# A graph layer with a routed FFN: the first W2 block one step earlier, routing's last stage one step earlier, and another PSUM bank for the last W2 block

**Profile.** How to read it: one execution, slowest core, us unless ns; L and a number is a source line. 1 busy time by engine, 2 the same in 40 slices (tenths; PEclk the granted TensorE clock), 3 DMA queues, 4 the chain that set the end, 5 groups by cost and what they waited for, 6 DMA issues and landing times.

```text
span 1590.9 us, 50021 instructions
## 1 busy us (share of the span) xinstructions
PE 1535.5 (97%) x14511; PEld 1332.9 (84%) x14511; DVE 1002.6 (63%) x3594; ACT 995.2 (63%) x2205; POOL 844.5 (53%) x796
## 2 busy tenths in 40 slices
PE   5679999999999999999999999999999999999995
PEld 2358888888888888888888888888888888888884
DVE  6876667667676666766666666676676666543332
ACT  7776666666666666666666666666666666455552
POOL 2635665655555566565555556666555555532222
PEclk9899999999999999999999999999999999999998
DMA  8855655566655566665555567565655645532322
GB/s 297 274 148 105 116 116 113 112 110 112 100 115 99 110 119 113 116 113 110 108 103 112 99 113 119 110 119 105 117 103 109 109 92 101 103 56 42 43 39 25
DMA packets 335463, 175.96 MB, mean 111 GB/s; under 512 B 248496, under 2 KB 324848, under 8 KB 335088
## 3 DMA queue, kind: packets, MB, share of 16 engines
q1 hardware_dynamic: 274560, 86.75, 28.7%
q0 software_dynamic: 50160, 69.24, 24.2%
q10 hardware_dynamic: 10496, 16.78, 3.1%
HBM read 35.93 MB, written 87.60 MB: 78 GB/s over the span
## 4 chain that ended last, share of the span: by engine, by line
PE 92%; DVE 2%; DMA 2%; issue 2%; ACT 1%; POOL 0%; POOLq 0%; SPq 0%; DVEq 0%; ACTq 0%
PE ps_all L983 44%; PE psy L1117 43%; PE psa L983 2%; DMA out<-res,tok 1%; PE ps_all L1032 1%; PE psl L983 1%; DMA w_bytes<-in_L_ffn_W 0%; ACT w_bytes L513 0%; PE pss L1043 0%; DMA records<-rec,dest 0%; PE pss L1038 0%; ACT xta L551 0%; DVE amax L967 0%; POOL records L453 0%; DMA xt<-records 0%
## 5 line engine op out<-in xcount | busy, mean ns | idle before, releaser
L983 PE MATMUL ps_all<-xt,w_bytes 128*128 128x256 f16 (+1 forms) x6816 | 735.6, 265 | 3.7 <-DMA xt<-records 3.5
L476 POOL DMA_INDIRECT out<-res,tok x263 | 424.3, 1613 | 579.8 <-DVE res L928 468.7
L1117 PE MATMUL psy<-w_bytes,hidden 128*128 x6312 | 711.1, 273 | 1.2 <-DVE res L917 1.1
L983 PEld LDWEIGHTS ps_all<-xt,w_bytes 128*128 x6816 | 638.5, 98 | 81.7 <-issue 6.5
L1117 PEld LDWEIGHTS psy<-w_bytes,hidden 128*128 128x128 f16 x6312 | 609.3, 98 | 75.6 <-issue 1.7
L942 DVE SCALAR_TENSOR_TENSOR hidden<-h,hidden 128x512 f16<-128x512 f32 x528 | 341.8, 689 | 444.5 <-ACT hidden L601 443.5
L587 ACT ACTIVATE h<-ps_all,b_col 128x256 f32<-128x256 f32 (+1 forms) x1136 | 432.3, 459 | 234.9 <-PE ps_all L983 171.0
L453 POOL DMA_INDIRECT records<-rec,dest x256 | 269.3, 1052 | 99.9 <-issue 78.6
L601 ACT ACTIVATE hidden<-h 128x512 f16<-128x512 f32 x528 | 306.3, 641 | 0.0
L555 ACT ACTIVATE shift<-amax,gb_col 128x1 f32<-128x1 f32 x128 | 37.7, 294 | 176.3 <-DVE amax L967 176.3
L445 POOL TENSOR_SCALAR var_eps<-mv 128x1 f32<-128x1 f32 x128 | 120.0, 938 | 49.3 <-DVE mv L641 49.0
(11 more groups left out here) (138 smaller groups left out, 755.7 us busy)
## 6 DMA issues: line engine op xcount, KB each, us to landing
xin<-in_x SPq DMA_DIRECT2D x64, 256.0 KB, 3.5
out<-xin SPq DMA_DIRECT2D x128, 128.0 KB, 2.3
w_bytes<-in_L_ffn_W ACTq DMA_DIRECT2D x14, 1024.0 KB, 6.1
out<-res,tok POOLq DMA_INDIRECT x263
records<-rec,dest POOLq DMA_INDIRECT x256, 2.8
xt<-records SPq DMA_TRANSPOSE x142, 4.1
hidden<-in_L_ffn_W ACTq DMA_DIRECT2D x2, 1024.0 KB, 6.1
meta<-records SPq DMA_DIRECT2D x121, 9.0 KB, 3.3
```

What stands on the lines that cost most here:

```text
L476: pool.indirect_dma_start(out=out, out_offset=bass.IndirectOffsetOnAxis(ap=tok[:, st.slot(off, 8), h:h + 1], axis=0), in_=res[:, slot, h, ...
L983: ins = pe.matmul(psum, a, b, start=n == 0, stop=n == len(parts) - 1)
L1117: ins = pe.matmul(psy[:, h, :], hidden[:, slot, k, c * SLOTS + h * P:c * SLOTS + (h + 1) * P], mats[h % len(mats)][kw], start=c == 0 and n ...
```

**Old kernel.**

| what | value |
|---|---|
| time, median of 3 (lowest, highest) | 1592.63 us (1590.62, 1594.18) |
| profiled execution: its time, its span | 1592.63 us, 1590.9 us |
| TensorE busy | 1535.5 us, 97% |
| VectorE, ScalarE, GpSimd busy | 1002.6, 995.2, 844.5 us |
| chain that ended last | PE 92%, DVE 2%, DMA 2%, issue 2%, ACT 1% |
| TensorE's waits in all for `psy` to be emptied (L917) | 1.1 us, once, before the last W2 block |
| that wait: eviction ended, W2 block began | 1572.48, 1572.61 us |
| indirect DMAs to the output after 1565 us | 5, begun 4.5 us apart |

**Task.**

```python
x = x + gnn(layernorm(x))          # A = adj @ x per graph; max over the features, plus a bias, relu
x = x + moe(layernorm(x))
# moe, N = 16384 tokens, D = 256, DFF = 1024, E = 8 experts, K = 2, cap = 5120
logits = xf @ Wr + br; probs = softmax(logits); topk_p, topk_i = top_k(probs, 2)
topk_w = topk_p / (sum(topk_p) + 1e-9)
pos  = place of each (token, choice) in its expert's queue;  keep = pos < cap
w_k  = where(keep, topk_w, 0);  w_norm = w_k / (sum over the token of w_k + 1e-9)
h    = gelu(expert_in @ W1 + b1);  expert_out = h @ W2 + b2
y[token] += expert_out[slot] * w_norm
```

**Patch.** The W2 block of tile 0 is issued in step 16, behind its own W1 block, and no longer in step 17; those of the other tiles stay in their steps. Routing's last stage (`route_rest`) is issued at the end of the step t % 4 == 0, right behind the places and the count of full tiles; before, it stood in the step after, between the second and the third piece of `hidden`. The last W2 block sums in `psa`, the bank of the graph product, waits for the last read of that (`amax_done`) and no longer for `y_read`, and VectorE empties it from there.

```diff
+        def y_bank(tile):
+
+            return psa[:].rearrange("p (h d) -> p h d", h=2) if tile == NF - 1 else psy
...
                 if part == 0 and st.at(GROUP, GRAPHS):
                     softmax(st, GROUP)
-                if part == 1 and st.at(GROUP + 1, GRAPHS):
-                    route_rest(st, GROUP + 1)
-
             def routing(st):
...
                     full_tiles(Chain(st, GROUP, TOP + SOFT + PLACE))
+                    route_rest(st, GROUP)
                 if part == 1 and st.at(GROUP + 1, GRAPHS):
...
-                        ins = dve.scalar_tensor_tensor(res[:, slot, h:h + n], psy[:, h:h + n], 1 / (HS * WS),
+                        ins = dve.scalar_tensor_tensor(res[:, slot, h:h + n], y_bank(st.t - off)[:, h:h + n], 1 / (HS * WS),
...
+            def down_block(tile):
+
+                slot = tile % 2
+                if tile == 0:
+                    pe.wait_ge(w_lo, 2 * E)
+                    pe.wait_ge(w_lo_act, 2 * E)
+                elif tile == NF - 1:
+                    pe.wait_ge(amax_done, GRAPHS)
+                else:
+                    pe.wait_ge(y_read, tile)
+                for c in range(FC):
+                    if c % 2 == 0:
+                        pe.wait_ge(h_done, FC // 2 * tile + c // 2 + 1)
+                    halves = halves_of(tile)
+                    mats = [[w_block(e, 2 + k, c * D, D)
+                             for k in range(2)] for e in experts[tile]]
+                    for n, (k, kw) in enumerate(((0, 0), (1, 0), (0, 1))):
+                        for h in range(halves):
+                            ins = pe.matmul(y_bank(tile)[:, h, :],
+                                            hidden[:, slot, k, c * SLOTS + h * P:c * SLOTS + (h + 1) * P],
+                                            mats[h % len(mats)][kw],
+                                            start=c == 0 and n == 0 and h == 0, stop=c == FC - 1 and n == 2 and h == halves - 1)
+                ins.then_inc(y_psum, 1)
...
-                off = LAG + 1
-                if st.at(off, NF):
-                    slot = st.slot(off, 2)
-                    if st.t == off:
-                        pe.wait_ge(w_lo, 2 * E)
-                        pe.wait_ge(w_lo_act, 2 * E)
-                    if st.later(off, 1):
-                        pe.wait_ge(y_read, st.val(off))
...
-                    ins.then_inc(y_psum, 1)
+                if st.t == LAG:
+                    down_block(0)
+                if st.at(LAG + 2, NF - 1):
+                    down_block(st.t - LAG - 1)
```

**After the run.** Run time went up by 0.98%.

The changed kernel takes 1608.03 us (1607.72 to 1609.43) beside 1592.86 us before: ratio 1.0098, 95% interval 1.0084 to 1.0112, about 15 us slower. Its profiled execution has a span of 1606.3 us, before 1590.9 us.

A forecast was written before the change was run, and what follows sets the result against it. TensorE was taken to bound the kernel where the change acts. From 1592.6 us, plus 11 for steady waits, plus 1 for the weight stage, minus 0.5 for the start, gave about 1604 us, range 1595 to 1616.

The forecast's parts named there:

- Slack against shift: Steady stage: W2 eviction starts 2.34 us later against slack 2.18 and 1.70 us; TensorE waits in 28 groups, about 11 us.
- the small figure: Lower end of TensorE's forecast wait per group in the steady stage, 0.29 us (upper end 0.77); most groups expected near it.
- Early first W2 block: Start of the kernel: first hidden piece is ready only at 105.9 us, so the 3.46 us gap stays; gain 0 to 1 us.
- Weight stage: Weight stage: later normalising delays ScalarE by about 1 us in each of three groups, partly absorbed; plus 1 us.
- The last block's own bank: End of the kernel: removes a 1.1 us wait, but five serial scatters of the last tiles end the kernel; gains nothing.
- The strongest rival: Second W1 block at full rate after filled gap, steady slack covers move: up to 5 us, 1588; faster 0.07, same 0.17.
- only the eviction matters: Steady stage: normalising, statistics and eviction all start 2.34 us later; TensorE's loss was counted from the eviction's slack alone.

**Why the prediction was right in sign and short in size.**

**Main cause.** Moving routing's last stage to the end of the step before put it ahead of the W2 bank's eviction in VectorE's queue, and that eviction frees the one bank that the next W2 block sums into. The trace after the change has 27 such waits, 12.9 us in all, each in the step behind the one in which routing takes the rows' places and counts the full tiles, and the W2 blocks fall back in 27 stairs from 0.98 to 15.42 us. With only this move made, the kernel took 1608.26 us (ratio 1.0099); with only this move undone, 1593.07 us (1.0002).

**Slack against shift: the mechanism as forecast, the size too small.** The prediction set the length of the stage, 2.34 us, against a slack of 1.7 to 2.2 us between eviction and W2 block, and expected 0.29 to 0.77 us a group, most of them small: 11 us. The measured stair is 0.39 to 0.79 us, but 1.22 us in the first group, 0.53 us on average, 14.4 us in all. The failed step is the size of this term, in two places. First, the eviction moved by 2.45 us and not by the stage's length: it begins 0.85 us behind the last operation that VectorE's program waits for, in the kernel before and after, and it moved with that operation (from 0.75 to 3.20 us behind the last operation on the count of full tiles). So the small figure is 2.45 + 0.13 - 2.18 = 0.40 us, not 0.29. Second, the spread does not come from the slack before: a group with 2.17 us has 0.79, one with 1.70 has 0.39. It comes from where VectorE stands in the changed kernel. In 18 groups that operation on the full tiles begins 7.53 to 7.67 us behind the start of the W2 block ahead, and the stair is 0.39 to 0.52 us. In six it begins later, at 7.82 to 8.38 us, with stairs of 0.67 to 0.79 and the 1.22 us. In the other three the eviction follows it 3.35 to 3.56 us later instead of 3.20, with stairs of 0.55 to 0.76. What made VectorE late in those groups stays open. That the large stairs come near the 0.77 us that the prediction had from a small slack is luck. It is 27 groups, not the 28 that were counted: the last one's steps have no graph product, and its slack was 3.97 us. So the time came to 1608 us where 1604 was forecast.

**Early first W2 block: nothing, as forecast.** The prediction said that it cannot start before the first piece of `hidden`, when the next tile lands anyway. It started at 106.91 us behind a gap of 3.41 us, and ran 7.07 us at a granted clock of 0.55 in its first half, mostly the lower of the clock's two levels (1.2 and 2.4 GHz), where before the second W1 block did so for 6.98 us (0.54): from the start of the first W1 block to that of the third it is 22.19 us, before 22.16. The gap kept its length and the slow clock only changed its victim. The Trainium skill (TensorE: Matmul & The Clock Gate, section "Why this matters for your kernels") warns that a long idle gap between bursts of matmuls puts the array back to half its clock. The trace agrees: behind this gap the clock was 0.55. The new waits, of 0.3 to 1.2 us, cost only their own time, as the clock stayed at 1.00 from 158 to 1418 us.

**Weight stage.** The prediction counted 1 us for later normalising in the steps that split the weights, ahead of the first W1 block. The first W1 block began 0.8 us later, but among the kernels of this study that start lay between 95.99 and 98.18 us, with no order by where the stage stood; with the stage put back it was 97.03 us, before 96.78. Whether the move costs there stays open, at that size.

**The last block's own bank: nothing, as forecast.** Its wait of 1.1 us is gone, but from the last but one W2 block to the end it is 24.8 us as before, as five scatters follow one another. The Trainium skill (Perfetto Trace Analysis, section "Matmuls") advises to rotate groups of matmuls through PSUM banks so that emptying one overlaps the next; this block shows that it works, beginning 0.38 us before the other bank's eviction began. That it would have spared the 27 waits in the middle was not tried.

**What else was held.** The strongest rival, that the move is free and the start is won, fails on both halves. A rival by which the early W2 block uses up VectorE's lead fails too, since with that block early and the stage put back there were no such waits. One simplification did not survive: that only the eviction matters. With the eviction put ahead of the stage, and normalising left behind it, the kernel took 1625.84 us: the wait moved on by one step (28 waits, 24.8 us); between the two, the trace shows ScalarE's gelu and VectorE's `hidden` late. With normalising on time and only the eviction late it took 1622.37 us. With both on time and the stage right behind them, it took 1593.05 us beside 1591.29, a difference within the noise (ratio 0.9997 to 1.0016). So in the changed kernel the late eviction is what TensorE waits for, and curing that alone, in this way, did not give the time back.

**What to carry to other kernels.**

Before work is moved along the queue of an engine that is not the bottleneck, read at the new place the slack of every result that stands behind it: from the end of the producer to the start of its user on the bottleneck engine. Here VectorE was busy 63% of the span and TensorE 97%, and still 2.45 us against 1.6 to 2.2 us of slack cost 0.5 us in every group. A stage without a waiting user belongs behind the operation that frees a single bank, and behind the one that feeds another engine.

**What the runs showed that was not expected.**

Emptying the bank first made things worse than leaving it late (1625.84 us beside 1608.03): two results had little slack, and in the trace the one that was pushed back made another engine's work late with it. And with the stage directly ahead of the eviction the wait was 0.98 us a group, against 0.3 to 0.7 us expected. In the steps where the stage was moved about, the eviction begins 0.84 to 0.86 us, in a few groups up to 1.21 us, behind the last operation that VectorE's program waits for, in every kernel here; the traces show the read of the expert's number between them. Normalising and statistics fill this time where they stand there; with the stage directly ahead of the eviction it was 0.84 us of idle time, and with the eviction put ahead of the stage 0.62 us.
